# A fused attention and ternary feed-forward layer: a two-column head, flips of the last row among the first hidden projections, eight buffers for |w|, later means

**Profile.** The page is one execution under the profiler, slowest core; times in us unless marked ns, Lnnn a source line. Parts: engine busy times, 40 slices in busy tenths (PEclk is TensorE's granted clock), DMA queues, the critical chain, the costliest instruction groups (busy, mean ns, idle before and its releaser), DMA issues.

```text
span 2225.9 us, 27445 instructions; the slowest of 8 cores (2213.0 to 2225.9 us)
## 1 busy us (share of the span) xinstructions
PE 2077.2 (93%) x9914; PEld 969.8 (44%) x9914; DVE 781.5 (35%) x1006; ACT 624.1 (28%) x975; POOL 450.6 (20%) x381
## 2 busy tenths in 40 slices
PE   2799999999598989989999959999999999999999
PEld 1344444556343434434444424444444444444444
DVE  3457823458743414267777641000000000000000
ACT  1456631112224363521311303030303030303030
POOL 4569940000013214133142223000000000000000
PEclk9999999999799999999999979999999999999999
DMA  8213212330346565444556676102020202020201
GB/s 172 95 67 114 105 58 38 49 63 3 121 140 230 164 220 187 141 161 161 182 180 201 214 124 235 57 20 76 19 76 19 76 20 76 21 79 19 82 10 48
DMA packets 97218, 229.44 MB, mean 103 GB/s; under 512 B 40768, under 2 KB 44992, under 8 KB 94656
## 3 DMA queue, kind: packets, MB, share of 16 engines
q1 hardware_dynamic: 46656, 170.94, 23.3%
q0 software_dynamic: 16256, 46.15, 7.8%
q10 hardware_dynamic: 34176, 10.60, 2.9%
HBM read 173.13 MB, written 58.72 MB: 104 GB/s over the span
## 4 chain that ended last, share of the span: by engine, by line
PE 72%; DMA 11%; DVE 7%; issue 4%; POOL 3%; ACT 1%; DVEq 0%; ACTq 0%; SPq 0%; POOLq 0%
PE psum L895 20%; PE psum L880 20%; DMA qk<-w 10%; PE psum L791 9%; PE psum L777 9%; PE psum L840 7%; PE psum L858 6%; DVE gb L587 1%; POOL xs L401 1%; DVE csum L606 1%; DVE gb L597 1%; POOL wa L348 1%; DMA xs<-x 1%; ACT qk L722 1%; DVE bns L426 1%
## 5 line engine op out<-in xcount | busy, mean ns | idle before, releaser
L840 PE MATMUL psum<-nt,qk 128*128 128x512 bf16 x2048 | 452.7, 383 | 32.7 <-ACT brep L713 17.4
L880 PE MATMUL psum<-nt,qk 128*128 128x512 bf16 x2048 | 443.3, 379 | 0.0
L895 PE MATMUL psum<-qk,wa 128*128 128x512 bf16 x2048 | 443.3, 379 | 0.0
L745 ACT ACTIVATE wa<-psum,pp 128x512 bf16<-128x512 f32 x256 | 175.8, 687 | 650.6 <-PE psum L880 650.6
L653 DVE TENSOR_TENSOR xs<-psum,xs 128x512 f32<-128x512 f32 x64 | 44.2, 691 | 832.0 <-PE psum L895 832.0
L840 PEld LDWEIGHTS psum<-nt,qk 128*128 128x128 bf16 x2048 | 201.1, 99 | 282.9 <-issue 48.9
L895 PEld LDWEIGHTS psum<-qk,wa 128*128 128x128 bf16 x2048 | 200.4, 98 | 241.6
L880 PEld LDWEIGHTS psum<-nt,qk 128*128 128x128 fp8e4 x2048 | 200.4, 98 | 241.6
L713 ACT ACTIVATE brep<-psum,pp 128x512 bf16<-128x512 f32 x256 | 171.0, 683 | 386.5 <-PE psum L840 385.2
L858 PE MATMUL psum<-wa,qk 128*128 128x512 bf16 x1024 | 230.2, 387 | 37.2 <-DVE qk L560 37.2
L777 PE MATMUL psum<-wa,nt 128*128 128x512 bf16 x1024 | 235.0, 389 | 18.9 <-DVE nt L465 18.9
(11 more groups left out here) (71 smaller groups left out, 982.7 us busy)
## 6 DMA issues: line engine op xcount, KB each, us to landing
qk<-w SPq DMA_DIRECT2D x128, 512.0 KB, 4.3
xs<-x SPq DMA_DIRECT2D x64, 512.0 KB, 3.8
x_h<-xs POOLq DMA_DIRECT2D x32, 512.0 KB, 3.3
xs<-x_h SPq DMA_DIRECT2D x32, 512.0 KB, 3.2
out<-xs SPq DMA_DIRECT2D x32, 512.0 KB, 2.6
nt_h<-nt SPq DMA_DIRECT2D x8, 1024.0 KB, 3.8
qk<-whid POOLq DMA_DIRECT2D x16, 512.0 KB, 8.4
nt<-nt_h SPq DMA_DIRECT2D x8, 1024.0 KB, 6.4
```

The lines of the kernel that those rows point to most:

```text
L745: a.activation(out=h_sb[j], in_=bank(k % 4), func=AF.Gelu, bias=fb1_pp[:, j:j + 1]).then_inc(s_h, 1)
L840: mm = p.matmul(bank((2 * k + h) % 4), whid_sb[c][:, (16 * h + j) * 128:(16 * h + j + 1) * 128], nt4[:, g % 2, c, :], start=(c == 0), stop ...
L880: mm = p.matmul(bank(k % 4), w1q_sb[c][:, j * 128:(j + 1) * 128], nt4[:, g % 2, c, :], start=(c == 0), stop=(c == 7))
L895: mm = p.matmul(bank(4 + m % 4), h_sb[j][:, (t % 4) * 128:(t % 4 + 1) * 128], w2_sb[j][:, n * 512:(n + 1) * 512], start=(j == 0), stop=(j ...
```

**Timings so far.**

| what | value |
|---|---|
| time, median of 3 runs | 2224.16 us (2223.72 to 2230.54) |
| the profiled execution: its time, and its span on the slowest core | 2227.57 us, 2225.9 us |
| busy share of the span: TensorE, VectorE, ScalarE, GpSimd | 93%, 35%, 28%, 20% |
| granted clock of TensorE, mean, share of full speed | 0.979 |
| TensorE busy in 0 to 90 us | 37.4 us |
| TensorE busy in 380 to 620 us (similarity and turn) | 215.8 us |
| TensorE busy in 660 to 960 us (groups 1 to 3) | 274.5 us |
| waits of TensorE before the output projection (L858) in 660 to 960 us | 6.7 us |
| TensorE busy in 960 to 1300 us (groups 4 to 7) | 312.7 us |
| TensorE busy in 1300 to 2226 us | 910.6 us |

**Reference program.**

```python
def layer(x):                      # x: (8, 4096, 1024) f32; each core has one batch element
    n = layernorm(layernorm(x)) * ln_g + ln_b           # two norms in a row
    v, gate = split(silu(n @ W_hidden + b_hidden))      # 1024 -> 2 * 2048
    qk = silu(n @ W_qk + b_qk)                          # 1024 -> 2048
    q, k = qk * g[0] + b[0], qk * g[1] + b[1]
    sim = einsum("bid,biD->bdD", q, k) / 4096           # 2048 x 2048, over tokens
    attn = softmax(sim, axis=-1)
    x = x + layernorm(x) + (v * attn.sum(-1)[:, None, :] * gate) @ W_out + b_out
    h = gelu(layernorm(x) @ ternary(W1).T + b1)         # 1024 -> 4096
    return x + h @ ternary(W2).T + b2

def ternary(w):
    s = max(mean(abs(w)), 1e-8)
    return clip(round(w / s), -1, 1)
```

**Modification.** The head takes tiles 0 to 3 through quarters 0 and 1, then tiles 4 to 7 through both, then quarters 2 and 3; GpSimd issues each quarter's weight loads between powers of the norms, the identity is loaded first and the bias row in four parts. Softmax rows 10 to 15 lie over two similarity blocks that are no longer read, so that `nt` is reloaded after exps 9 and 10; the flips of row 15 come after step 0 of the gated stage, the own span of row 15 is read during row 14, and silus 0 to 3, in buffers of their own, are placed around exps 14 and 15. The |w| pieces get eight buffers (steps 16 to 61), the quantising keeps the two old ones (64 pieces in steps 66 to 121), and the means are made in steps 64 and 65. Semaphore declarations and counts are left out below, and the indentation of the inner parts is reduced.

```diff
 HEAD = 8
-ORDER = [(t, n) for n in range(4) for t in range(HEAD)]
+ORDER = [(t, n) for n in range(2) for t in range(4)]
+ORDER += [(t, n) for t in range(4, HEAD) for n in range(2)]
+ORDER += [(t, n) for n in range(2, 4) for t in range(HEAD)]
...
 def transpose_at(k):
-    if k < HEAD:
-        return [k]
-    return [t for t in range(HEAD, NT) if PLACE[(t, 0)] - 3 == k]
+    return [t for t in range(NT)
+            if PLACE[(t, 0)] - (0 if t < 4 else 1 if t < HEAD else 3) == k]
...
-USED_AT = [16 + i * 44 // 64 for i in range(64)] + [64 + i for i in range(64)]
-def used_at(k, i0=0, i1=128):
-    return [i for i in range(i0, i1) if USED_AT[i] == k]
+SUM_AT = [16 + i * 46 // 64 for i in range(64)]
+QUANT_AT = [66 + i * 56 // 64 for i in range(64)]
+def pieces_at(table, k):
+    return [i for i in range(64) if table[i] == k]
...
 nt4 = nt.rearrange("p (s c m) -> p s c m", s=2, c=8)
-urow = [nt.bitcast(F32)[:, r * 2048:(r + 1) * 2048] for r in range(2)]
+urow = [(nt.bitcast(F32) if i < 10 else qk[:, 32768:40960].bitcast(F32))
+        [:, (i % 2) * 2048:(i % 2 + 1) * 2048] for i in range(16)]
...
 work = qk[:, 49152:65536].bitcast(F32)
-abuf = nt[:]
+sumst = [w1q.bitcast(F32)[:, r * 1024:(r + 1) * 1024] for r in range(8)]
...
+vfirst = [qk[:, 40960 + r * 512:40960 + (r + 1) * 512] for r in range(8)]
...
+def vg(k, h):
+    return vfirst[2 * k + h] if k < 4 else vring[2 * (k % 4) + h]
...
         def load_nt(g):
-            if g == 0:
-                sp.wait_ge(s_e, 15)
-            elif g == 1:
-                sp.wait_ge(s_e, 16)
+            if g < 2:
+                sp.wait_ge(s_e, 9 + g)
...
+        load_nt(0)
+        load_nt(1)
         sp.wait_ge(s_g, len(SPANS))
+        for i in range(2):
+            sp.dma_start(out=stage[i], in_=rows(wout_d, i)).then_inc(s_ldw[i], 16)
...
-        load_nt(0)
-        for i in range(2):
-            sp.dma_start(out=stage[i], in_=rows(wout_d, i)).then_inc(s_ldw[i], 16)
-        load_nt(1)
...
             return rows(w2_d, i - 32)
-        def load_stage(i):
+        def load_sum(i):
+            if i >= 8:
+                sp.wait_ge(s_abs, i - 7)
+            sp.dma_start(out=sumst[i % 8], in_=weight(i)).then_inc(s_lds[i % 8], 16)
+        def load_quant(i):
             if i < 2:
                 sp.wait_ge(s_wo, 15 + i)
-            elif i < 66:
-                sp.wait_ge(s_abs, i - 1)
             else:
-                sp.wait_ge(s_q2, i - 65)
-            sp.dma_start(out=stage[i % 2], in_=weight(i % 64)
-                         ).then_inc(s_ldw[i % 2], 16)
-            if i >= 100:
-                store_w2(i - 100)
+                sp.wait_ge(s_q2, i - 1)
+            sp.dma_start(out=stage[i % 2], in_=weight(i)).then_inc(s_ldw[i % 2], 16)
+            if i >= 36:
+                store_w2(i - 36)
...
+        sp.wait_ge(s_e, 16)
+        sp.wait_ge(s_a, 4)
+        for i in range(8):
+            load_sum(i)
+        load_quant(0)
+        load_quant(1)
         for g in range(8):
-            if g == 0:
-                load_stage(0)
-                load_stage(1)
-            elif g < 7:
+            if 1 <= g < 7:
...
             for j in range(16):
                 if j in (0, 4, 8) and g > 0:
                     reload_x(4 * g + j // 4)
-                for i in used_at(16 * g + j, 0, 126):
-                    load_stage(i + 2)
+                for i in pieces_at(SUM_AT, 16 * g + j):
+                    if i + 8 < 64:
+                        load_sum(i + 8)
+                for i in pieces_at(QUANT_AT, 16 * g + j):
+                    if i + 2 < 64:
+                        load_quant(i + 2)
+                    if i == 63:
+                        for m in range(28, 32):
+                            store_w2(m)
             reload_x(4 * g + 3)
-        for i in range(28, 32):
-            store_w2(i)
...
     def _(g):
-        for n in range(4):
+        def load_wqk(n):
...
                             ).then_inc(s_w[n], 16)
-            if n == 0:
-                g.memset(half[:], -0.5).then_inc(s_half, 1)
...
+        g.memset(half[:], -0.5).then_inc(s_half, 1)
+        load_wqk(0)
         g.wait_ge(s_half, 1)
-        for t in range(4):
-            power(t)
-        done = 4
+        power(0)
+        load_wqk(1)
+        power(1)
+        power(2)
+        load_wqk(2)
+        power(3)
+        power(4)
+        load_wqk(3)
+        done = 5
         for k, (t, n) in enumerate(ORDER):
-            want = min(NT, t + 5) if k >= 4 * HEAD else min(HEAD + 1, 5 + k)
+            want = min(NT, max(tt for tt, _ in ORDER[:k + 1]) + 3)
...
             def own(k):
-                _, b0, b1 = SPANS[k]
+                r, b0, b1 = SPANS[k]
...
                 v.wait_ge(s_keep, KEEPS_TO[k + 1])
-                v.scalar_tensor_tensor(out=u[:, b0 * 128:b1 * 128],
+                v.scalar_tensor_tensor(out=urow[r][:, b0 * 128:b1 * 128],
                                        in0=bank(k % 4, (b1 - b0) * 128),
-                                       scalar=g0_pp[:, i:i + 1],
+                                       scalar=g0_pp[:, r:r + 1],
...
-            own(SPANS_TO[i])
+            if i < 15:
+                own(SPANS_TO[i])
...
                                        op0=ALU.mult, op1=ALU.mult).then_inc(s_uf, 1)
+            if i == 14:
+                v.wait_ge(s_e, 14)
+                own(SPANS_TO[15])
...
             if k >= 16 and k % 16 == 0:
                 v.wait_ge(s_po, 8 * (k // 16))
-            v.tensor_mul(a_sb[k % 16], vring[2 * (k % 4)], vring[2 * (k % 4) + 1]
-                         ).then_inc(s_a, 1)
+            v.tensor_mul(a_sb[k % 16], vg(k, 0), vg(k, 1)).then_inc(s_a, 1)
...
                                     ).then_inc(s_wo, 1)
-                for i in used_at(16 * g + j, 64, 128):
-                    quantise(i - 64)
+                if (g, j) == (4, 0):
+                    v.wait_ge(s_abs, 64)
+                    for m in range(2):
+                        v.reduce_sum(wmean[:, m:m + 1], wabs[:, 32 * m:32 * m + 32], axis=AX
+                                     ).then_inc(s_absr, 1)
+                if (g, j) == (4, 1):
+                    v.wait_ge(s_mm, 1)
+                    v.tensor_scalar(out=wmean[:, 6:8], in0=bank(4, 2),
...
+                    v.wait_ge(s_mean, 3)
+                for i in pieces_at(QUANT_AT, 16 * g + j):
+                    quantise(i)
...
     def _(a):
+        a.dma_start(out=idf[:], in_=iden_d).then_inc(s_id, 16)
...
         a.dma_start(out=brow, in_=lnb_d.partition_broadcast(128)).then_inc(s_gb, 16)
-        a.dma_start(out=idf[:], in_=iden_d).then_inc(s_id, 16)
-        a.dma_start(out=brep[:], in_=bqk_d.partition_broadcast(128)).then_inc(s_bq, 16)
+        for n in range(4):
+            a.dma_start(out=brep[:, n * 512:(n + 1) * 512],
+                        in_=bqk_d[:, n * 512:(n + 1) * 512].partition_broadcast(128)
+                        ).then_inc(s_bq[n], 16)
...
         def prefill(k):
             n = ORDER[k][1]
+            a.wait_ge(s_bq[n], 16)
...
-        a.wait_ge(s_bq, 16)
...
         def expo(i):
             a.wait_ge(s_mxs, i + 1)
-            a.activation(out=urow[i % 2], in_=urow[i % 2], func=AF.Exp,
+            a.activation(out=urow[i], in_=urow[i], func=AF.Exp,
...
         a.wait_ge(s_n, NT)
-        for i in range(16):
+        for i in range(15):
...
                 if i >= 4:
-                    a.wait_ge(s_flip, FLIPS_TO[i + 1] if i < 15 else len(FLIPS))
+                    a.wait_ge(s_flip, FLIPS_TO[i + 1])
...
             if i >= 1:
                 expo(i - 1)
-        expo(15)
...
             if k >= 4:
                 a.wait_ge(s_a, k - 3)
-            else:
+            if k == 4:
...
             for h in range(2):
                 a.wait_ge(s_hid, 2 * k + h + 1)
-                a.activation(out=vring[2 * (k % 4) + h], in_=bank((2 * k + h) % 4),
+                a.activation(out=vg(k, h), in_=bank((2 * k + h) % 4),
...
         a.wait_ge(s_pp, 64)
-        for k in range(128):
+        silu(0)
+        silu(1)
+        expo(14)
+        silu(2)
+        silu(3)
+        expo(15)
+        for k in range(4, 128):
             silu(k)
-            for i in used_at(k, 0, 64):
-                a.wait_ge(s_ldw[i % 2], 16 * (8 + i // 2 + 1))
-                a.activation(out=stage[i % 2], in_=stage[i % 2], func=AF.Abs,
+            for i in pieces_at(SUM_AT, k):
+                a.wait_ge(s_lds[i % 8], 16 * (i // 8 + 1))
+                a.activation(out=sumst[i % 8], in_=sumst[i % 8], func=AF.Abs,
...
+        def flips(i):
+            for f in range(FLIPS_TO[i], FLIPS_TO[i + 1] if i < 15 else len(FLIPS)):
+                _, j0, j1 = FLIPS[f]
+                p.wait_ge(s_keep, KEEPS_TO[SPANS_TO[i - 1] + 1])
+                if f >= 4:
+                    p.wait_ge(s_uf, f - 3)
+                else:
+                    p.wait_ge(s_r, 4)
+                for j in range(j0, j1):
+                    store, slot = slot_of(j, i)
```

(45 more changed lines are left out.)

**After the run.** Change in run time: -2.6%.

| | before | after |
|---|---|---|
| median of 4 runs, us | 2225.05 (2223.72 to 2230.54) | 2168.05 (2158.34 to 2186.62) |
| ratio to before, 95% interval | | 0.9744, 0.9703 to 0.9784 |
| the profiled execution: its time, its span | 2227.57, 2225.9 | 2177.04, 2175.4 |
| spans of the eight cores, us | 2213.0 to 2225.9 | 2148.1 to 2175.4 |

A forecast was written before the change was run, and what follows sets the result against it. TensorE was taken as the bound, busy 93% of the span with about 149 us idle. Savings of 22 + 14 + 19 + 8 = 63 us, rounded down to 58, gave 2166 us, range 2138 to 2194.

The forecast's parts named there:

- contention of loads: Whole kernel: the 63 us of summed savings were rounded down to 58 us because loads might contend.
- the sums of |w|: Groups before the means: eight buffers remove most of TensorE's 17.4 us silu waits and 6.7 us output-projection waits; saving 19 us.
- The head: Start of kernel: earlier first tile and two-column staircase, less what GpSimd's sums take back; saving 22 us.
- The first tile about 10 us earlier: Head: with the power between weight loads, the first norm's 10.58 us wait shrinks and the first tile comes about 10 us earlier.
- GpSimd must finish eight sums before power 5, which takes part back: Head: GpSimd must finish eight sums before power 5, giving back part of the gain; no separate size.
- The two-column order: Head: the staircase gives TensorE eight more pieces while the norms pace it; no separate size.
- The turn from similarity to the hidden projections: Six projections run over the last two softmax rows; silu 4 still waits behind exp 15, w_out scaling may lag; saving 14 us.
- The means: Means stage: TensorE's 9.7 us wait largely becomes running; counted with the quantising in one saving of 8 us.
- The quantising: Last groups: the 20.5 us wait at the last group goes, less new lag; with the means, saving 8 us.
- the give-back: Ends of groups 4 to 6: 64 pieces in 56 steps with two buffers bring new lag, some 20 us.
- The strongest way to a slower time: Quantising falls 20 us further behind in groups 4 to 7, head and turn gain little: about 2235 us; slower 0.03.

**Why the time came out within half a per cent of the forecast, and which terms were off.**

The forecast was 2166 us, from 63 us of savings in four places, rounded down to 58 for contention of loads. Measured were 2168.05 us, 57.0 us less than before. The direction and the sum held, the terms did not all, and part of the close agreement is luck. Stages are medians over the eight cores of one profiled execution; projection k is the first matmul of group k's output projection.

- **The main cause of the gain is the eight buffers for the sums of |w|, and this term was under-sized.** The forecast gave them 19 us: most of 17.4 us of waits for silus held up on ScalarE by weights that had not landed, and 6.7 us of waits of the output projection. The three groups with these sums became 29.7 us shorter (279.6 to 249.9 us). With two buffers put back alone they took 276.5 us, so 26.6 us are the buffers, and the kernel took 2181 to 2188 us. The forecast priced the waits and left out what else they cost: on core 3 all but 1.2 us of 23.0 us of idle time went, and the same matmuls took 7.3 us less besides. About 5 of the 7.3 us are the clock: with the waits the granted clock fell three times to half for 3 to 4 us and was 0.98 on average, without them it was 1.00 throughout. The other 2 us or so are the ends of 13 more bursts of matmuls. The Trainium skill, "TensorE: Matmul & The Clock Gate", section "HAM oscillation — how this bites in real kernels", describes a kernel in which TensorE's waits for DMAs take it back and forth between 1.2 and 2.4 GHz. The trace agrees in the three falls to half, though here TensorE itself waited for silus and gated products, and ScalarE for the DMAs.

- **The head: 22 us forecast, 20.1 measured, but not by the steps given.** "The first tile about 10 us earlier" missed: over the eight cores the first norm came 14.0 us earlier in the median (31.3 to 17.3 us), yet the first projection then stood 7.7 to 14.3 us for its weights and began only 5.6 us earlier (35.4 to 29.8 us). "GpSimd must finish eight sums before power 5, which takes part back" missed too. By the new order, and in the trace, GpSimd makes power 5 after three pieces (a copy and two sums) and power 6 after eight. Nor did a power hold up a norm there: before the norm of tile 5 VectorE waited 4.41 us for the next tile of x, and then only 0.24 us, on its own last pass. The two-column order was forecast rightly in kind: with the old order put back alone the similarity stage began 10.0 us later. With all weight loads ahead of the powers, as before, it began 8.3 us later. So, if the parts add, the gain is half the order and nearly half powers between loads. That the powers could bring this much rests on the identity being loaded early as well, as VectorE's first statistics stand behind it; the two were not tried apart. What the powers bring is mostly on the tiles behind the first: in five profiled kernels with this head the first projection began anywhere from 29.8 to 33.4 us, and the similarity stage from 286.0 to 287.8 us in all of them.

- **The turn from similarity to the hidden projections: 14 us forecast, 8.8 measured.** The mechanism was right: with the first four silus moved behind the last exp, and nothing else changed, TensorE stood 18.67 us after two steps and the stretch from the start of the similarity stage to the first output projection went from 332.0 to 341.6 us. The size was not: in the kernel before, that stretch was 340.8 us, and on core 3 the wait of 13.1 us for nt went, but two waits for silus (2.7 and 4.8 us) took its place, the second, before step 6, as the forecast said, since silu 4 needs a gated product that stands behind exp 15. The 8.8 us are rather low: this stretch holds the low clock of cores 0 and 1, and in the five other profiled kernels that kept this turn it took 328.3 to 331.1 us instead of 332.0.

- **The means: largely as forecast.** TensorE's wait of 9.7 us for the means is one of 3.2 us, and the stage with it is 7.7 us shorter. TensorE now has two steps to run before it needs VectorE's sum, and the sum stands behind the norms of group 3 on VectorE.

- **The quantising: the give-back was forecast at some 20 us and is 22.4 us** (3.5, 10.8 and 8.1 us in groups 4, 5 and 6, from one projection to the next), against 22.2 us won at the last group, where the loads now end before the transposing reloads start. From projection 4 to the feed-forward part nothing changed at all, 308.0 us before and after. The faster pace is the cause of the give-back: with one piece quantised a step, alone, projection 5 to 6 and 6 to 7 were 9.9 and 7.0 us shorter and the last stage 15.7 us longer. What stands behind it is the loop of two buffers: with a third buffer, alone, VectorE's waits for pieces fell from 49.4 to 11.3 us, the 308.0 us became 278.6, and the kernel took 2127 to 2133 us. The strongest way to a slower time, this loop falling 20 us further behind in each of four groups, was wrong in size: three groups lost 22.4 us together, and the last, which has pieces only in its first ten steps, lost none.

- **The sum agrees better than it deserves.** By stages the change is worth 66.9 us to the start of the feed-forward part; 63 us were forecast before rounding, with the sums of |w| 10.7 us too small, the turn 5.2 us and the head 1.9 us too large. The 5 us taken off for contention of loads have no counterpart in groups 1 to 3, where the DMA of core 3 moved 216 GB/s after and 192 before, and no wait of ScalarE for a load was left; whether loads held each other up in the head, where the first projection waited for its weights, was not tried. What separates 66.9 from the measured 57.0 us is that in two of four runs cores 0 and 1 had a lower mean granted clock (0.964 to 0.975); the other two runs took 2158.34 and 2159.05 us, 66 to 67 us less than before and 7 us under the forecast. The median of all four comes within 2 us of the forecast because these two runs made it longer, and that was no part of the forecast.

**What to carry to other kernels.**

A wait of TensorE costs more than its length when the granted clock drops behind it, and a little more for each break in a row of matmuls: take the stage's length against the same stage without waits (here 93.2 and 83.3 us a group on average), not the sum of the waits. When a loop of two buffers waits for its load before almost every piece, asking for pieces faster only moves the wait (308.0 us against 303.8 with the slower pace); a third buffer of 4 KB a partition took out 29 us. And when one operand of a first matmul is brought forward, look up when the other lands: 14.0 us won on the first norm were worth 5.6 us at the first projection.

**What was not expected of the hardware.**

The granted clock of two cores stood between the two levels that the other rows show, half and full. In the profiled run of the kernel after, TensorE of core 1 was never idle from 580 to 700 us, and its clock was 0.81 of full speed (window, busy times, clock, DMA share, GB/s):

```profile
580.00:700.00 120.00, 120.00 (x456) 49.58 (x455) 44.29 (x70) 42.24 (x69) 29.50 (x21) 0.81 0.75 222
```

Core 2, on the same die, over the same stretch of its own time:

```profile
580.00:700.00 120.00, 115.18 (x524) 51.76 (x525) 51.16 (x81) 58.12 (x96) 28.93 (x21) 0.97 0.77 251
```

Core 1 ran 456 matmuls in 120 us and core 2 524. Core 0 showed 0.81 too. It is no average of the two levels: read in steps of 10 us, core 1 is at 0.81 in every step from 590 to 700 us. The Trainium skill, "TensorE: Matmul & The Clock Gate", section "Seeing it yourself", tells of a peak-current limiter that takes a whole die to 13/16 of the clock, which is 81%, once three of its cores run dense matmuls. The value agrees with the 0.81 here; that it holds the whole die does not, as cores 2 and 3 of this die showed 0.97 and 0.99 in this stretch. Why these two cores, and why in this stretch, stays open.

The first quarter of W_qk (eight loads, issued by 6.0 us) kept the first projection waiting until 33.20 us on core 3, beside the loads of x, of the rows of the first norm and of the bias. The time to land of all W_qk loads of core 3 was 4.6 to 28.2 us, with 18.3 us as the median. Which of the other loads delayed them was not tried.
